# Two-layer decoder on one core: the third expert slot's rows requested first, and a new order of work on four engines in the last layer

**Profile.** One profiled execution on the slowest core, in us unless ns is written; L12 is line 12 of the kernel. 1 busy time (PEld: TensorE's weight loads), 2 busy tenths in 40 slices (PEclk: granted clock), 3 DMA queues, 4 the chain that ended last, 5 costly groups with the idle time before them and its releaser, 6 DMA issues. The chain is left out here.

```text
span 1344.8 us, 21004 instructions
## 1 busy us (share of the span) xinstructions
PE 1073.1 (80%) x6765; PEld 895.6 (67%) x6770; DVE 936.4 (70%) x1861; ACT 591.8 (44%) x1626; POOL 359.6 (27%) x494
## 2 busy tenths in 40 slices
PE   0589999766888599998344798889888898897887
PEld 0478888644366488887122687677767787786787
DVE  4689999765774022222599998989898998989231
ACT  0244444141263232232022556567566656747552
POOL 1001011100034200000400435436262633536232
PEclk9889999885896799999667799999999999999899
DMA  8015710002402566664440000000000000000000
GB/s 286 19 71 184 237 49 5 0 1 109 174 1 94 197 226 226 242 222 153 172 203 1 1 1 1 8 0 8 0 4 4 0 8 0 8 0 9 1 9 9
DMA packets 24263, 98.88 MB, mean 74 GB/s; under 512 B 3761, under 2 KB 15217, under 8 KB 17617
## 3 DMA queue, kind: packets, MB, share of 16 engines
q1 hardware_dynamic: 16368, 73.60, 14.8%
q10 hardware_dynamic: 5200, 17.37, 3.9%
q0 software_dynamic: 2640, 7.21, 1.6%
HBM read 87.96 MB, written 21.76 MB: 82 GB/s over the span
## 5 line engine op out<-in xcount | busy, mean ns | idle before, releaser
L1989 PE MATMUL bank<-n_hA_hi_reduced,ffn_h 128*128 128x256 f32 x512 | 126.8, 290 | 9.2 <-POOL n_hA_lo_reduced L1812 5.5
L1989 PE MATMUL bank<-n_hB_hi_reduced,ffn_h 128*128 128x256 f32 x512 | 129.9, 296 | 1.5 <-DVE n_hB_lo_reduced L2326 1.5
L1989 PE MATMUL bank<-n_hB_lo_reduced,ffn_h 128*128 128x256 f32 x512 | 125.4, 287 | 0.0
L1989 PE MATMUL bank<-n_hA_lo_reduced,ffn_h 128*128 128x256 f32 x512 | 123.8, 284 | 0.0
L1606 ACT ACTIVATE e_hT<-bank,e_b 128x128 f32<-128x128 f32 x184 | 52.4, 368 | 135.4 <-PE bank L1549 135.4
L1989 PEld LDWEIGHTS bank<-n_hA_hi_reduced,ffn_h 128*128 128x128 f32 x512 | 99.2, 194 | 11.0 <-POOL n_hA_lo_reduced L1812 10.2
L1989 PEld LDWEIGHTS bank<-n_hB_hi_reduced,ffn_h 128*128 128x128 f32 x512 | 101.1, 197 | 3.3 <-issue 3.3
L2240 DVE TENSOR_TENSOR d_prod<-d_qk,d_xT 128x512 f32<-128x512 f32 x128 | 102.6, 841 | 0.5
L1989 PEld LDWEIGHTS bank<-n_hB_lo_reduced,ffn_h 128*128 128x128 f32 x512 | 101.0, 197 | 1.7 <-issue 1.7
L1989 PEld LDWEIGHTS bank<-n_hA_lo_reduced,ffn_h 128*128 128x128 f32 x512 | 99.1, 194 | 0.2
L1631 DVE TENSOR_TENSOR e_y<-bank,e_b 128x256 f32<-128x256 f32 x23 | 9.8, 424 | 125.3 <-PE bank L1561 125.3
(11 more groups left out here) (344 smaller groups left out, 2686.1 us busy)
## 6 DMA issues: line engine op xcount, KB each, us to landing
e_w<-in_W SPq DMA_DIRECT2D x23, 1024.0 KB, 5.2
ffn_weights<-in_F ACTq DMA_DIRECT2D x2, 5632.0 KB, 20.8
e_piece<-ffn_weights SPq DMA_DIRECT2D x11, 1024.0 KB, 4.8
ffn_h<-ffn_weights SPq DMA_DIRECT2D x2, 4096.0 KB, 18.8
w2e<-in_W SPq DMA_DIRECT2D x1, 4096.0 KB, 13.2
w2e<-in_W SPq DMA_DIRECT2D x2, 2048.0 KB, 16.6
ffn_w<-ffn_weights SPq DMA_DIRECT2D x3, 1024.0 KB, 7.4
expert_rows<-zero ACTq DMA_DIRECT2D x1, 2944.0 KB, 10.7
```

The lines of the kernel that those rows point to most:

```text
L1989: last = nc.tensor.matmul(F[f % 2][:, 0:PAIR], weight(w[:, k, f * P:(f + 1) * P], fast), operand(src[part][1][:, k, :], fast), start=(c == ...
```

**Starting point.**

| | us |
|---|---|
| median of 3 runs | 1346.78 (1346.11 to 1347.29) |
| profiled execution | 1346.4 (its span 1344.8) |
| TensorE busy | 1073.1 (80%) |
| VectorE busy | 936.4 (70%) |
| ScalarE busy | 591.8 (44%) |
| GpSimd busy | 359.6 (27%) |
| mean granted TensorE clock | 0.917 of full |

**Reference program.**

```python
# layer 0: linear attention, 8-bit cross attention with a feed-forward, top-1 of 8 experts
x = ln(x + attn0(x)); x = ln(x + xattn0(x, ctx)); x = ln(x + experts(x))
# layer 1, worked out in the kernel's last stage ("layer 1" below), per head of 16 features
q, k, v = x @ WQ.T, x @ WK.T, x @ WV.T
tran = einsum("bldh,blhe->blde", softmax(k over a head's features), v)
x = ln(x + einsum("blhd,blde->blhe", softmax(q), tran))      # contexts, attended
xn = ln(x) * gamma + beta
p = softmax(mask(xn @ Wq @ K.T / 8)) ; x = ln(x + p @ V @ Wo + bo)   # 16 heads of 64
h = silu(x @ w1.T * s1) * (x @ w2.T * s2)
h = gelu(h @ h1.T * t1) ; h = gelu(h @ h2.T * t2)                  # 1024 x 1024 each
x = ln(x + h @ w3.T * s3)
```

**Patch.** In the expert stage SyncE requests the rows of slot 2 as soon as the rows of slot 0 are turned, ahead of three loads of 0.75, 1 and 1 MB; slot 2's weights stay behind them. In the last stage each of GpSimd, TensorE, ScalarE and VectorE does the same operations in another order. On VectorE the last three quarters of `attended` of tile 1, its sum, and the norm behind it move to the next trip, so a fourth trip is unrolled at either end. No operation is added or dropped.

```diff
--- before.py
+++ after.py
@@ -1505,11 +1505,14 @@
                 sp.wait_ge(h_done, 2 * n - 2)
                 weights(n, u)

+            sp.wait_ge(xs_turned, 1)
+            rows(2, 0)
             sp.wait_ge(m.weights_copied, 32)
             sp.dma_start(m.wqkv1[:, :, :], ins["wqkv1"]).then_inc(m.early_loaded, 16)
             sp.dma_start(m.w1[:, :, :].rearrange("p k n -> p (k n)"), m.ffn[:, 0:2 * FF]).then_inc(m.early_loaded, 16)
             sp.dma_start(piece[:, :], m.ffn[:, 0:2 * FF]).then_inc(piece_loaded, 16)
-            following(2, 0)
+            sp.wait_ge(h_done, 2)
+            weights(2, 0)
             with sp.Fori(0, TRIPS) as i:
                 for u in range(2):
                     following(2 * i + 3 + u, 1 - u)
@@ -1832,32 +1835,32 @@

                 if not (isinstance(n, int) and n < 2):
                     tile(x_powered, n, 0)
-                tile(attn_powered, n - 1, 0)
-                if isinstance(n, int) and n == 1:
-                    x_powered(2, 1, 0)
-                pair(gated_product, n - 2, 0, 2)
+                pair(gated_product, n - 2, 0, 4)
                 pair(gate_lower, n - 2, 0, 1)
-                pair(gated_product, n - 2, 2, 4)
+                pair(gated_product, n - 2, 4, 6)
                 pair(gate_lower, n - 2, 1, 2)
-                pair(gated_product, n - 2, 4, 5)
+                pair(gated_product, n - 2, 6, 7)
                 pair(gate_lower, n - 2, 2, 3)
-                pair(gated_product, n - 2, 5, 8)
+                pair(gated_product, n - 2, 7, 8)
                 pair(gate_lower, n - 2, 3, 8)
-                row_of(added, n - 3, 1)
                 row_of(y_powered, n - 3, 0)
-                pair(lower_parts, n - 2, 0, 0, 2)
                 row_of(y_powered, n - 3, 1)
-                pair(lower_parts, n - 2, 0, 2, 5)
-                tile(attn_powered, n - 1, 1)
                 if not (isinstance(n, int) and n == 0):
                     tile(x_powered, n, 1)
-                pair(lower_parts, n - 2, 0, 5, 8)
+                pair(lower_parts, n - 2, 0, 0, 3)
+                tile(attn_powered, n - 1, 1)
+                pair(lower_parts, n - 2, 0, 3, 8)
                 tile(out_powered, n - 1, 0)
+                pair(lower_parts, n - 2, 1, 0, 2)
                 tile(x5_kept, n - 1, 0)
-                pair(lower_parts, n - 2, 1, 0, 8)
+                pair(lower_parts, n - 2, 1, 2, 8)
                 tile(out_powered, n - 1, 1)
+                row_of(added, n - 2, 0)
+                tile(attn_powered, n, 0)
+                if isinstance(n, int) and n == 0:
+                    x_powered(2, 1, 0)
+                row_of(added, n - 2, 1)
                 tile(x5_kept, n - 1, 1)
-                row_of(added, n - 2, 0)

             for u in range(2):
                 g.wait_ge(m.y_stored[u], 16 * ((NS + 1 - u) // 2))
@@ -2007,25 +2010,27 @@
                 tile(qkv, n, 0)
                 pair(hidden, n - 2, 0, 0, 2, fast)
                 tile(turned_probs, n - 1, 0)
-                pair(hidden, n - 2, 0, 2, 7, fast)
+                pair(hidden, n - 2, 0, 2, 6, fast)
                 tile(summed, n - 1, 0)
+                pair(hidden, n - 2, 0, 6, 7, fast)
                 tile(turned_xn, n - 1, 1)
                 pair(hidden, n - 2, 0, 7, 8, fast)
+                tile(scores, n - 1, 1)
+                pair(hidden, n - 2, 1, 0, 2, fast)
                 tile(turned_x3, n, 1)
-                tile(scores, n - 1, 1)
-                pair(hidden, n - 2, 1, 0, 3, fast)
+                pair(hidden, n - 2, 1, 2, 3, fast)
+                tile(qkv, n, 1)
                 tile(turned_x5, n - 1, 0)
                 pair(hidden, n - 2, 1, 3, 5, fast)
-                tile(qkv, n, 1)
                 tile(turned_probs, n - 1, 1)
                 pair(hidden, n - 2, 1, 5, 8, fast)
                 tile(summed, n - 1, 1)
                 row_of(final, n - 2, 0, fast)
+                tile(turned_x5, n - 1, 1)
                 row_of(final, n - 2, 1, fast)
-                tile(turned_x5, n - 1, 1)
-                pair(first, n - 1, 0, 4, fast)
+                pair(first, n - 1, 0, 2, fast)
                 tile(turned_xn, n, 0)
-                pair(first, n - 1, 4, 8, fast)
+                pair(first, n - 1, 2, 8, fast)
                 tile(scores, n, 0)

             def turns(fast):
@@ -2130,33 +2135,34 @@
                 tile(x3_copied, n, 0)
                 pair(gate_upper, n - 2, 7, 8)
                 tile(score_exp, n - 1, 0)
-                pair(hidden, n - 2, 0, 0, 5)
+                pair(hidden, n - 2, 0, 0, 3)
+                tile(v_copied, n, 0)
+                pair(hidden, n - 2, 0, 3, 4)
                 tile(probs_copied, n - 1, 0)
-                pair(hidden, n - 2, 0, 5, 7)
+                pair(hidden, n - 2, 0, 4, 6)
                 tile(qk_exp, n, 0)
                 tile(xn_copied, n - 1, 1)
-                pair(hidden, n - 2, 0, 7, 8)
-                tile(v_copied, n, 0)
-                pair(hidden, n - 2, 1, 0, 1)
+                pair(hidden, n - 2, 0, 6, 8)
+                pair(hidden, n - 2, 1, 0, 2)
                 tile(x3_copied, n, 1)
-                pair(hidden, n - 2, 1, 1, 3)
+                pair(hidden, n - 2, 1, 2, 3)
                 tile(score_exp, n - 1, 1)
                 pair(hidden, n - 2, 1, 3, 4)
+                tile(v_copied, n, 1)
+                pair(hidden, n - 2, 1, 4, 5)
                 tile(x5_copied, n - 1, 0)
-                tile(v_copied, n, 1)
-                pair(hidden, n - 2, 1, 4, 6)
                 tile(probs_copied, n - 1, 1)
-                pair(hidden, n - 2, 1, 6, 8)
+                pair(hidden, n - 2, 1, 5, 8)
                 tile(x5_copied, n - 1, 1)
                 tile(qk_exp, n, 1)
-                pair(first, n - 1, 0, 2)
+                pair(first, n - 1, 0, 4)
                 pair(gate_upper, n - 1, 0, 1)
-                pair(first, n - 1, 2, 4)
-                pair(gate_upper, n - 1, 1, 2)
                 pair(first, n - 1, 4, 6)
                 tile(xn_copied, n, 0)
+                pair(gate_upper, n - 1, 1, 2)
+                pair(first, n - 1, 6, 7)
                 pair(gate_upper, n - 1, 2, 4)
-                pair(first, n - 1, 6, 8)
+                pair(first, n - 1, 7, 8)
                 pair(gate_upper, n - 1, 4, 7)

             for n in range(2):
@@ -2339,65 +2345,65 @@

                 if not (isinstance(n, int) and n == 1):
                     tile(x3_moments, n, 0)
+                row_of(y_normed, n - 4, 1)
+                tile(attended, n - 2, 1, 1)
+                tile(attended, n - 2, 1, 2)
+                tile(attended, n - 2, 1, 3)
+                tile(attention_summed, n - 2, 1)
+                tile(prepared, n - 1, 0)
+                tile(x4_and_xn, n - 2, 1)
+                tile(out_summed, n - 2, 0)
                 tile(x3_normed, n - 1, 1)
-                tile(out_summed, n - 2, 0)
                 tile(softmaxes, n - 1, 0)
                 tile(contexts, n - 1, 0, 0)
+                tile(contexts, n - 1, 0, 1)
+                tile(scores_max, n - 2, 1)
+                tile(contexts, n - 1, 0, 2)
                 tile(x5_normed, n - 2, 0)
-                tile(scores_max, n - 2, 1)
-                tile(contexts, n - 1, 0, 1)
-                tile(contexts, n - 1, 0, 2)
                 tile(contexts, n - 1, 0, 3)
+                tile(attended, n - 1, 0, 0)
                 tile(probabilities, n - 2, 1)
-                tile(attended, n - 1, 0, 0)
                 tile(attended, n - 1, 0, 1)
-                tile(x5_split, n - 2, 0)
+                tile(prepared, n - 1, 1)
                 tile(attended, n - 1, 0, 2)
                 tile(attended, n - 1, 0, 3)
                 tile(out_summed, n - 2, 1)
-                tile(prepared, n - 1, 1)
+                tile(x5_split, n - 2, 0)
                 tile(x5_normed, n - 2, 1)
                 if isinstance(n, int) and n == LAST + 3:
                     last_lower_parts(0)
                     last_lower_parts(1)
                 row_of(sums_read, n - 3, 0)
+                tile(attention_summed, n - 1, 0)
+                tile(x5_split, n - 2, 1)
                 row_of(sums_read, n - 3, 1)
-                tile(x5_split, n - 2, 1)
                 if isinstance(n, int) and n == LAST + 2:
                     last_gates()
-                tile(attention_summed, n - 1, 0)
-                row_of(y_moments, n - 3, 0)
                 tile(softmaxes, n - 1, 1)
                 tile(x4_and_xn, n - 1, 0)
                 if isinstance(n, int) and n == 1:
                     x3_moments(2, 1, 0)
                 tile(contexts, n - 1, 1, 0)
                 tile(contexts, n - 1, 1, 1)
+                tile(x3_normed, n, 0)
                 tile(contexts, n - 1, 1, 2)
-                tile(x3_normed, n, 0)
+                row_of(y_moments, n - 3, 0)
                 tile(scores_max, n - 1, 0)
+                tile(x3_moments, n, 1)
```

(21 more changed lines are left out.)

**Forecast.** The prediction took VectorE to set the last layer, with only its idle time to win. From 1346.8 us it took 3.5 us for the rows and 7 us for the steady trips, giving 1336 us, range 1322 to 1347.

**Effect.** Run time went down by 0.92%.

The changed kernel takes 1331.16 us (1330.94 to 1334.96, 4 runs) against 1346.44 us (1345.02 to 1347.29, 4 runs) on the same chip. The medians differ by 15.3 us. The ratio estimated from the runs is 0.9908 with a 95% interval of 0.9888 to 0.9927, which stands for 12.4 us (9.8 to 15.1). Its profiled execution took 1330.94 us with a span of 1329.2 us. TensorE is busy 1073.9 us, VectorE 932.8, ScalarE 591.1, GpSimd 352.0.

The account below looks back on a forecast made before the run.

Parts of the forecast that it names:

- The rows: Expert stage: requesting slot 2's rows first nearly removes TensorE's 4.43 us wait, up to 1 us may return; -3.5 us.
- The steady trips: Last layer, VectorE's steady trips of 76.17 us: a net 1 to 1.5 us gained a trip over six trips, -7 us.
- The wait for the scores' exponents: Last layer: part of VectorE's 2.75 us wait for tile 1's exponents stays, as ScalarE keeps three GELU units ahead of them.
- The wait behind it: Last layer: VectorE's 1.32 us wait before the attended product's sum, seen in one trip, may be met in each.
- Arithmetic does not change, so only VectorE's idle time can be won: Last layer: VectorE is busy 69.9 us of each 76.17 us trip, and only the idle remainder can shrink.
- Where the gain sits: Last layer: VectorE sets the trip and its new order cuts its waits; the four engines' new fixed orders count as risk.
- Filling and draining: Last layer, both ends of the pipeline: no gain or loss, counted as zero.
- The way to the other side: ScalarE's value copy or TensorE's later transposes delay VectorE 2 us in each of eight trips, 16 us: about 1359 us.

**Why the prediction was right, and which of its steps were wrong.**

- **The rows.** The forecast was that requesting the third slot's rows ahead of 2.8 MB of other loads removes nearly all of a 4.43 us wait and gives back up to 1 us, net 3.5 us. Measured: the wait is gone, 0.56 us returns at the next slot, the last stage's weight loads are issued 3.5 us sooner, and with this part alone the kernel took 1339.32 against 1342.65 us (0.9978, 0.9964 to 0.9993). Right. The product that was forecast to be wanted at about 465 us began at 465.37.

- **The steady trips: direction right, mis-sized.** The forecast was 1 to 1.5 us a trip over six trips, 7 us. Measured: 1.6 us a trip over five (383.9 to 375.9 us), or 1.8 us at the full granted clock (76.1 to 74.3 us), and 2.3 us more in the sixth trip: 10.3 us. The last stage as a whole brought 12.1 of the 15.6 us between the two spans, or 9.4 of 12.4 us by the ratios.

- **The wait for the scores' exponents.** The forecast had part of it staying, since ScalarE has the same three GELU units ahead of the exponents. It fell further, from 15.3 to 3.4 us in five trips. The units are the same, but they are done sooner relative to the maxima: before, the first exponent began 7.0 us after the maxima began (1028.26 to 1035.27), now 4.1 us (1095.85 to 1099.99), as VectorE does one more quarter of the contexts ahead of the maxima.

- **The wait behind it.** The forecast was that the 1.32 us wait for the product of probabilities and values would be met in each trip, as fewer operations stand ahead of it. Right in kind, too small in size: it was met three times in five trips before, 2.9 us in all, and is now met in each, 9.8 us in all and up to 2.9 us at a time. It took back more than half of what the exponents gave.

- **"Arithmetic does not change, so only VectorE's idle time can be won": wrong.** Its busy time fell by 3.2 of the 8.0 us, with the same operations: the ten writes of the normed rows took 4.1 us instead of 8.0. With VectorE's old order among the others' new ones its busy time was 331.9 us instead of the 348.5 us before, while idle time rose to 48.9 us; 10.6 of these 16.6 us are its two-input products (114.5 against 125.1 us). How long those take depends on when GpSimd works: with GpSimd's order alone put back they took 128.7 us, against 124.7 in the changed kernel.

- **Where the gain sits: the step that failed.** The forecast credited the gain to VectorE's order and counted the other engines' orders only as a risk. VectorE's order (with the rows) alone made the kernel slower, 1349.74 against 1342.65 us (1.0058); at an equal granted clock of 0.98 its trips were as long as with the rows alone (77.3 to 77.6 us). The main cause of the last stage's gain is that the new orders are one schedule. VectorE does attention work while the exponents of the scores run, which cuts its wait for them from 15.3 to 3.4 us in five trips, and the other engines' orders keep new waits from taking its place: ScalarE has the exponents of keys and queries and the value copy ready when VectorE then wants them, and TensorE turns tile 1's rows ahead of the second half of the closing product, so that ScalarE can go on to its exponents. With ScalarE's order alone put back the kernel is slower than before (1350.17 against 1342.19 us, 1.0070), and VectorE waits 16.6 us in five trips for just these two. With TensorE's order alone put back VectorE waits 5.9 us for the exponents of tile 1, none in the changed kernel. Moving one GELU unit of ScalarE back ahead of the exponents of keys and queries was enough to lose all that the last stage had brought (1343.78 against 1344.98 us, 0.9995, where the rows alone gave 0.9978). VectorE's and ScalarE's orders with the rows, without TensorE's and GpSimd's, gave 0.9977, no more than the rows alone. Putting back TensorE's order alone leaves 0.9968, VectorE's 0.9962, GpSimd's 0.9937. By the ratios the losses with one order put back are 22 us for ScalarE's, 8 for TensorE's, 7 for VectorE's and 4 for GpSimd's, 41 us against a last-stage gain of 9 us: they are not shares of it. Part of them goes with a lower granted clock, which was 0.96 in the five trips with ScalarE's order put back and 0.98 in the changed kernel; what lowers it was not tested.

- **Filling and draining, counted as zero.** 1.0 us came in the filling, and 1.0 us at the end, where TensorE's last transposes now stand ahead of a product; 0.3 us was lost behind that.

- **The way to the other side.** It was named as ScalarE's value copy or TensorE's later transposes making VectorE wait 2 us more in each trip, about 12 us slower in all. For the value copy the mechanism is real: with ScalarE's order put back VectorE waits 1.4 us a trip for the value copy and 1.9 us for the exponents of keys and queries. ScalarE's new order is what keeps these away, and reading that part of the change would have made the forecast firmer. The later transposes are harmless: with those of tile 1 put back ahead of the scores the kernel took 1329.52 us (0.9886), no more and no less within the intervals.

Open: which step of TensorE's order carries its 8 us. Moving the transposes behind the scores does not (put back, 1329.52 us, 0.9886). With TensorE's old order its waits for the gate copies and the last split are back, 12.3 us in five trips, and so is VectorE's wait of 5.9 us for the exponents of tile 1. Both point to the transposes ahead of the closing product's second half, but that step was not run by itself. The three steps of GpSimd's order were not separated either.

**What to carry to other kernels.**

When engines with fixed orders are tied by semaphores, price a new order as a whole: list, for each operation moved earlier on one engine, what it needs and from which place in the other engine's order that comes. A wait that is filled by pulling work ahead tends to come back at the next wait of the same chain, so add up all waits of a trip, not the longest. Compare stretches at an equal granted clock before a difference is put down to a wait. Here it paid to have an operation that needs another ScalarE table stand ahead of a unit that waits for TensorE, so that the table load fell into idle time.

**What the runs showed of the hardware.**

VectorE's multiplications take longer while GpSimd works, and GpSimd's too. In the five trips before, of the rows that hold two of the multiplications of contexts and attended sums, the 13 with no GpSimd work beside them took 1.29 us on average and the 56 with at least 0.3 us of it 1.68 us, up to 2.26 us. From the timeline of the changed kernel, VectorE and then GpSimd in the same stretch:

```profile
1057.82 2.35 DVE L2246 TENSOR_TENSOR d_prod<-d_qk,d_xT 128x512 f32<-128x512 f32 x2
...
1067.49 1.29 DVE L2258 TENSOR_TENSOR d_prod<-d_qk,d_T 128x512 f32<-128x512 f32 x2
```

```profile
1053.97 0.73 POOL L1809 TENSOR_TENSOR n_hA_lo<-n_hA_lo,n_hB_lo 128x256 f32<-128x256 f32 x1 [0.17 <-ACT n_hB_lo L2110]
...
1058.44 1.18 POOL L1809 TENSOR_TENSOR n_hA_lo<-n_hA_lo,n_hB_lo 128x256 f32<-128x256 f32 x1
```

The first VectorE row has GpSimd's work beside it; at the second GpSimd is idle (from 1065.4 to 1072.3 us). The same GpSimd operation takes 0.73 us beside a reduction of VectorE and 1.18 us beside its products. VectorE's reductions keep their 1.27 us with or without GpSimd. So VectorE's idle time and its busy time can trade: a wait that falls where GpSimd works can cost less than its length. The write of the normed rows, which reads one tile, varied too, 0.80 us before and 0.41 us in the changed kernel; what lengthens it was not tested. The Trainium skill, SBUF — State Buffer, section "SBUF: two separate sides", says that a VectorE operation with two SBUF inputs and a GpSimd operation that reads SBUF take turns on a shared port pair, held for the whole instruction. The trace agrees: the two-input products lengthen (1.29 to 1.68 us), the one-input reductions do not (1.27 us).

A table load of ScalarE took 1.28 us, and the next exponent began 0.02 us after it; the operation ahead of it had ended 0.01 us before it (changed kernel, timeline):

```profile
1098.21 0.47 ACT L2130 ACTIVATE n_hA_lo<-bank,sc 128x256 f32<-128x256 f32 x1
1098.69 1.28 ACT L2089 ACT_TABLE_LOAD   x1
1099.99 0.31 ACT L2089 ACTIVATE d_pr<-bank,d_score_max 128x64 f32<-128x64 f32 x1
```

The Trainium skill, ScalarE: Activation LUTs, section "What ACT_TABLE_LOAD costs", gives about 1283 ns for the load and about 1380 ns for a drain, 2.66 us a switch. The load agrees. No drain of that size is seen between these instructions: from the end of the operation ahead to the next exponent it is 1.31 us, and the measurement decides here.
